# One more wait in front of a GpSimd subtraction in a two-layer attention and expert kernel

## What was changed

GpSimd's subtraction for quarter 3 (E0 is 8) waits, beside the rounded part of that quarter, for the second increment of the semaphore that VectorE raises at the end of step b_w2, so for b_w2.0 and b_w2.1.

```diff
                     j = int(s[5])
                     pool.wait_ge(sem["we_hi_done"], j + 1)
+                    if j == E0 // 2 - 1:
+                        pool.wait_ge(sem["b_weights_done"], TWO)
                     nc.gpsimd.tensor_tensor(we_lo[:, j], we[j], we_hi[:, j].bitcast(F32), ALU.subtract).then_inc(sem[f"{s}_done"], 1)
```

## The program it belongs to

```python
def _L0_ffn_ref(x, Wg, bg, We, be):          # x is layer-normed
    gate = softmax(x @ Wg + bg)              # 8 experts
    topk_vals, topk_idx = top_k(gate, 2)
    gate_sparse = ...                        # the two values at their experts, 0 elsewhere
    gate_sparse = gate_sparse / sum(gate_sparse)
    y = einsum('bsi,eoi->bseo', x, We) + be
    return einsum('bseo,bse->bso', y, gate_sparse)

x = x + tanh(g_xattn[0]) * retention(layernorm(x), ctx, ctx)
x = x + tanh(g_ffn[0])   * _L0_ffn_ref(layernorm(x), ...)
x = x + tanh(g_xattn[1]) * attention(ctx, layernorm(x), ctx)
x = x + tanh(g_ffn[1])   * mixed_expert_attention(layernorm(x))
```

## Baseline

| what | value |
|---|---|
| time, median of 3 runs | 129.76 us (129.67 to 130.63) |
| the profiled execution: its own time | 130.19 us |
| the profiled execution: span of the slowest core (7) | 128.4 us |
| spans of cores 0 to 7, us | 127.4, 127.2, 127.1, 127.9, 127.6, 128.0, 127.3, 128.4 |
| mean granted clock of cores 0 to 7 | 0.976, 0.977, 0.978, 0.978, 0.982, 0.970, 0.988, 0.975 |
| busy on core 7: TensorE, VectorE, ScalarE, GpSimd | 117.2, 100.3, 56.1, 40.9 us |
| TensorE's wait for b_wt, cores 0 to 3 / cores 4 to 7 | 1.3 / 1.8 us |
| granted clock at 34 to 36 us, cores 4, 5, 6, 7 | 1.00, 0.50, 1.00, 0.50 |
| granted clock at 28 to 34 us, cores 0 to 3 | 0.81 |

### One profiled run, no edit

How to read it: one execution, slowest core, us unless ns; L and a number is a source line. 1 busy time by engine, 2 the same in 40 slices (tenths; PEclk the granted TensorE clock), 3 DMA queues, 4 the chain that set the end, 5 groups by cost and what they waited for, 6 DMA issues and landing times.

```text
span 128.4 us, 3590 instructions; the slowest of 8 cores (127.1 to 128.4 us)
## 1 busy us (share of the span) xinstructions
PE 117.2 (91%) x1264; PEld 97.6 (76%) x1264; DVE 100.3 (78%) x320; ACT 56.1 (44%) x152; POOL 40.9 (32%) x78
## 2 busy tenths in 40 slices
PE   6969999994999999999999999989997999979891
PEld 6958999992878878786878877778694988668660
DVE  0346997689588996998985999799797979994671
ACT  3011182672502109120434766283666678629800
POOL 0245889307065022300435900705070000100240
PEclk9999998899689999999999999999999999999999
DMA  4999999999700000000000000000000000000022
GB/s 103 201 284 308 289 325 304 377 327 352 274 25 5 0 0 3 3 0 0 5 0 5 0 0 5 5 3 0 0 5 0 0 5 5 5 0 5 0 82 82
DMA packets 3185, 10.89 MB, mean 85 GB/s; under 512 B 352, under 2 KB 1120, under 8 KB 2912
## 3 DMA queue, kind: packets, MB, share of 16 engines
q1 hardware_dynamic: 3168, 10.67, 26.7%
HBM read 10.14 MB, written 0.52 MB: 83 GB/s over the span
## 4 chain that ended last, share of the span: by engine, by line
PE 76%; DVE 9%; DMA 6%; issue 4%; SPq 2%; DVEq 1%; ACT 0%
PE bank L950 51%; PE bank L983 7%; DMA held<-data 6%; PE bank L993 6%; PE bank L1010 6%; PE bank L955 3%; PE bank L1000 2%; DVE b_wt L738 2%; SPq L319 2%; PE bank L1123 1%; PE bank L1074 1%; DVE c_yt L816 1%; DVE e_ty L788 1%; DVEq L301 1%; DVE e_smx L767 1%
## 5 line engine op out<-in xcount | busy, mean ns | idle before, releaser
L452 ACT ACTIVATE held<-bank 128x512 f32<-128x512 f32 x32 | 16.7, 607 | 11.0 <-PE bank L1000 10.8
L760 DVE SCALAR_TENSOR_TENSOR held<-bank,b_wt,held 128x256 f32<-128x256 f32 x32 | 15.3, 480 | 1.5 <-PE bank L950 0.3
L950 PE MATMUL bank<-held 128*128 128x128 f32 (+1 forms) x80 | 13.5, 315 | 1.3 <-DMA held<-data 1.3
L950 PEld LDWEIGHTS bank<-held 128*128 128x128 f32 x80 | 11.5, 204 | 2.0 <-DMA held<-data 1.5
L950 PE MATMUL bank<-we_h,b_th 128*128 128x512 f32 x32 | 11.6, 444 | 0.0
L950 PE MATMUL bank<-we_l,b_th 128*128 128x512 f32 x32 | 10.5, 410 | 0.0
L950 PE MATMUL bank<-we_h,b_tl 128*128 128x512 f32 x32 | 10.4, 407 | 0.0
L767 DVE TENSOR_REDUCE c_smx<-bank 128x4 f32<-128x512 f32 x16 | 10.1, 679 | 0.1
L767 DVE TENSOR_REDUCE e_smx<-bank 128x4 f32<-128x512 f32 x16 | 10.0, 678 | 0.1
L942 DVE SCALAR_TENSOR_TENSOR d_wx<-held,d_e 128x512 f32 x12 | 8.6, 741 | 1.8 <-issue 0.9
L950 PE MATMUL bank<-d_t,d_wx 128*128 128x128 f32 x64 | 8.9, 284 | 0.0
(11 more groups left out here) (168 smaller groups left out, 277.3 us busy)
## 6 DMA issues: line engine op xcount, KB each, us to landing
held<-data SPq DMA_DIRECT2D x1, 3072.0 KB, 25.8
held<-data SPq DMA_DIRECT2D x4, 512.0 KB, 11.5
held<-data SPq DMA_DIRECT2D x5, 256.0 KB, 9.0
held<-data SPq DMA_DIRECT2D x3, 384.0 KB, 8.2
held<-data SPq DMA_DIRECT2D x1, 1024.0 KB, 15.9
held<-data SPq DMA_DIRECT2D x1, 640.0 KB, 26.7
out<-e_out SPq DMA_DIRECT2D x4, 128.0 KB, 1.7
held<-data SPq DMA_DIRECT2D x1, 320.0 KB, 5.6
```

The lines of the kernel that those rows point to most:

```text
L452: nc.scalar.activation(pt[s][g][:, :, :], tiles(psum(f"{s}_u{g}", t)), ACT.Exp).then_inc(sem[f"{s}_u.free"], 1)
L760: nc.vector.scalar_tensor_tensor(stream[t], psum(s[:4], t)[:, i * D:(i + 1) * D], b_wt[now][:, e:e + 1], stream[t], ALU.mult, ALU.add).the ...
L950: return nc.tensor.matmul(dst, lhs, rhs, start=k == 0, stop=k == last)
```

## Measured

The edit saved 1.4% of the run time.

The changed kernel takes 128.17 us (median of 4 runs, 128.11 to 128.31) against 130.01 us of the kernel before (4 runs). The ratio is 0.986, with a 95% interval of 0.983 to 0.990: 1.84 us less. The profiled execution took 128.22 us, its longest span is 126.3 us. All times here are medians without the runs in which the cores of a die ran longer at a lower clock (one of six with the gap filled, two of six of the changed kernel run again, all of 139 to 141 us) and without one of ten, of 130.85 us, with the gap put back. Lines of code behind the change have moved by two, so L738 of before is L740, and L950 is L952.

The account below looks back on a forecast made before the run. TensorE was taken as the limit from 29 to 38 us, with one long wait for gate weights. The slowest core may lose 1.3 to 2.9 us, some given back: 129.76 - 1.9 = 127.9 us, range 126.7 to 129.2 us.

Parts of the forecast that it names:

- The two instructions contend for access to SBUF: At 29.7 us VectorE's second gate-weight multiply (2430 ns against 279 ns) ends with GpSimd's subtraction, read as contention for SBUF.
- The transpose starts 1.85 us earlier on core 7, 1.3 us on cores 0 to 3: TensorE's gap before the gate-weight transpose goes: minus 1.85 us on core 7, minus 1.3 us on die 0.
- The clock: Second term: without the gap, the granted clock of 0.50 from 34 us may stay away on cores 5 and 7.
- VectorE gives some back: Some of the 1.3 to 2.9 us is given back where VectorE, busy 78% of the span, is close behind TensorE.
- The later subtraction leaves its first user over 3 us of slack: Subtraction ends at about 32.3 us; the first batch's last expert product starts at 35.9 us at the earliest.
- A setup multiply is held by 0.5 us inside VectorE's idle time: Beside the moved subtraction, a small VectorE setup multiply may be held by about 0.5 us, inside VectorE's own idle time.

## Afterwards

### Why the prediction was right, and where it was off

The forecast was 127.9 us (a gain of 1.9 us), and 128.17 us was measured (a gain of 1.84 us, ratio 0.986). The mechanism held; that the two gains agree within 0.1 us is in part luck. The forecast took 1.9 us out of a span of 1.3 to 2.9 us without working it out, one of its terms was too small and another reached further than it said, and the slowest core after the change was one of those that gained least. On another chip the same change gained 2.8 us.

The main cause of the measured gain is that TensorE no longer stands still for 1.3 to 1.8 us before it transposes the gate weights. It stood still because VectorE's tiny multiply was held by GpSimd's subtraction of the expert weights: the multiply took 2.43 us, and takes 0.29 us now. That this gap is the cause is shown. With VectorE left free but TensorE made to stand still until the subtraction's end (2.4 us), the kernel took 130.35 us, 0.3% more than the kernel before beside it. With the subtraction at its old place and the multiply in a form that also writes out an accumulator (it leaves out one constant factor, and the work is the same), the gap was gone and the kernel took 126.90 us, 2.3% less than before.

- *The two instructions contend for access to SBUF.* The exclusion is shown: in the accumulator form the multiply took 0.28 us beside the subtraction, and with the subtraction cut in two it was held 1.28 us, to the end of the first half. That it is a port of SBUF is not shown by a run. The Trainium skill, page "SBUF — State Buffer", section "Who interferes with whom", says that VectorE and GpSimd share a pair of ports, that whichever comes second is blocked for the whole instruction, and that the tensor_scalar form that also writes its accumulator stays out of it. The traces agree, with the numbers just given.
- *The transpose starts 1.85 us earlier on core 7, 1.3 us on cores 0 to 3.* Measured from the matmuls before it: 2.00 us (2.87 to 0.87) and 1.49 us (2.54 to 1.05). At the end cores 0 to 3 gained 1.7 us; the forecast had only 1.3 us for them. This term was too small by 0.4 us.
- *The clock.* The forecast gave cores 5 and 7 a second gain, as the granted clock fell to 0.50 behind the gap. It did: these two gained 2.4 and 2.9 us, cores 4 and 6, whose clock had stayed at 1.00, gained 1.7 us. With the gap filled up to 0.8 us by useless matmuls and all else as before, no core's clock fell and the kernel took 128.96 us, 0.9 us less. In 15 runs of the kernel before beside it, 51 of 120 cores had a mean clock below 0.99 and were 1.2 us longer than the others, and the slowest core was always one of these. The forecast read this second term as one of two cores; by these runs it belongs to nearly every run of the kernel before, and moved the maximum by about 0.9 us.
- *VectorE gives some back.* It did, and the chain of waits shows it from 31 us on. At the second pair of layer norms cores 5 and 7 were 3.7 us ahead of before, at the transpose of batch 2's gate weights 2.8 to 2.9 us, at the end 2.4 to 2.9 us. Before, the chain behind the held multiply was TensorE's; after, it was VectorE's and GpSimd's up to 44 us.
- *The later subtraction leaves its first user over 3 us of slack.* This failed. The first user (core 7) came at 33.67 us, not 35.9 us, since the clock did not fall and the stretch began 0.4 us sooner. The subtraction ended at 29.80 + 2.38 = 32.18 us, so 1.5 us were left. It cost nothing here.
- *A setup multiply is held by 0.5 us inside VectorE's idle time.* Too kind in both parts. It was held 0.57 us on core 1 and 0.79 us on core 7, and stood on the chain of waits. Moved behind the subtraction, it freed VectorE for a wait of 0.77 us on TensorE, so most was idle time; both the part behind the gap and the median time became 0.2 us shorter (127.01 to 126.77 us).

The slowest core is not the same before and after, and this kept the first result at 1.84 us. Before, the slowest core was 7, which gained most. After, it is core 1, of the group that gained least (in all four runs the slowest was core 1 or core 3), and in the traced run its first stage happened to end last (its last matmuls ahead of the transpose start at 30.09 us, those of the others at 28.8 to 29.3 us). So the slowest core's span fell by 2.1 us, from 128.4 to 126.3 us, where core 7's own fell by 3.3 us. On another chip, where that group ran at a granted clock of 1.00 instead of 0.81 in the first stage, the changed kernel took 127.01 us and gained 2.8 us.

### What to carry to other kernels

When a VectorE instruction on a few elements shows a duration of microseconds, look at GpSimd's timeline at the same time: if both end together, the order of the two is the cost, and the short one on TensorE's path should go first, or the long one be cut. A wait added to an engine with slack can be a gain; its price is what the long instruction will now hold instead, so list the instructions of the same form that follow. Price a gap of TensorE at its length plus what the clock loses behind it, core by core, and check which core will be the slowest afterwards: a loss that strikes four cores in ten (51 of 120 here) sets nearly every run's maximum over eight.

### What the runs showed of the hardware

- GpSimd's tensor_tensor of 128x1024 (2.34 to 2.39 us) held VectorE's plain tensor_scalar, on 128x8 and on 128x2 elements, to its own end. It did not hold scalar_tensor_tensor with one operand in PSUM (0.47 to 0.48 us), bn_stats (0.43 us) or the tensor_scalar with accumulator (0.28 us).
- The same gap does not have the same effect on all cores. Behind 1.8 us of idle time the granted clock fell to 0.50 on cores 5 and 7 and stayed at 1.00 on cores 4 and 6 of one run. Over 15 runs on another chip 51 of 120 cores had the lower mean clock, 1.2 us longer in span. Behind a gap of 0.9 us, with the subtraction in halves, none of 32 did, and behind one of 0.8 us, with useless matmuls ahead of it, none of 40.
- On the first chip cores 0 to 3 ran at a granted clock of 0.81 for 10 us and more, neither of the two levels: two 128x512 matmuls took 0.69 us there, at 1.00 0.63 us. The same program on another chip ran at 1.00 in that stretch and took 127.01 us instead of 128.17 us.
